# Interleaving the next slot's aggregation with the last eight u5 matmuls in a gated graph network

### What is the reference?

```python
h = x
for _ in range(3):
    a_in = a_out = einsum('nm,bmd->bnd', adj, h)
    av = concatenate([a_in, a_out], axis=-1)
    z = sigmoid(lin(av, w3_w, w3_b) + lin(h, u3_w, u3_b))
    r = sigmoid(lin(av, w4_w, w4_b) + lin(h, u3_w, u3_b))
    hv = tanh(lin(av, w5_w, w5_b) + lin(r * h, u5_w, u5_b))
    h = (1.0 - z) * h + z * hv
out = layernorm(x + h)
```

### Which lines change?

The aggregation block behind u5 is gone. A new function issues the 12 matmuls of u5 in their old order, and behind each of the last eight it issues one fp32 matmul of the next slot's aggregation. The signals keep their meaning: `c_done` comes with the last u5 matmul of each output half (the 6th and the 12th), `a_done` with the fourth aggregation matmul of each half.

```diff
+            def last_product_and_next_a(i, k):
+
+                s, t = where(k)
+                parts_of_a = [(c, b) for c in range(C) for b in range(GB)]
+                u5 = [(o, c, w, d) for o in range(C) for c in range(C) for w, d in PASSES]
+                ahead = len(u5) - len(parts_of_a)
+                for n, (o, c, w, d) in enumerate(u5):
+                    end = (c, w, d) == (C - 1, *PASSES[-1])
+                    mm = pe.matmul(ps_c[:, o, :], wt["u5"][:, w, c, o * P:(o + 1) * P], rh[:, d, c, :],
+                                   start=False, stop=end, skip_group_check=True)
+                    if end:
+                        mm.then_inc(c_done, 1)
+                    if n < ahead:
+                        continue
+                    half, b = parts_of_a[n - ahead]
+                    if b == 0 and t > 0:
+                        pe.wait_ge(tok_in[s][half], tok_in_by(i, t - 1))
+                    elif b == 0 and half == 0:
+                        pe.wait_ge(x_loaded[s], i * 16 + 16)
+                    state = x_in[s][:, b, half * P:(half + 1) * P] if t == 0 else tok[s][:, half, b, :]
+                    mm = pe.matmul(ps_a[:, half, b * N:(b + 1) * N], state, adj[:, :], start=True, stop=True)
+                    if b == GB - 1:
+                        mm.then_inc(a_done, 1)
+
             def slot(i, k, first, last):
...
                 pe.wait_ge(rh_lo_done, by_slot(i, k, 1))
-                for o in range(C):
-                    gate(ps_c, o, "u5", rh, False, True).then_inc(c_done, 1)
-
-                aggregate(*after(i, k))
+                last_product_and_next_a(*after(i, k))
```

### Where does the old version spend its time?

How to read it: one execution, slowest core, us unless ns; L and a number is a source line. 1 busy time by engine, 2 the same in 40 slices (tenths; PEclk the granted TensorE clock), 3 DMA queues, 4 the chain that set the end, 5 groups by cost and what they waited for, 6 DMA issues and landing times.

```text
span 1501.3 us, 21709 instructions
## 1 busy us (share of the span) xinstructions
PE 1483.8 (99%) x7328; PEld 1256.6 (84%) x7328; DVE 1198.8 (80%) x2163; ACT 842.0 (56%) x1354; POOL 61.0 (4%) x77
## 2 busy tenths in 40 slices
PE   8999999999999999999999999999999999999997
PEld 6888888888888888888888888888888888888886
DVE  6778878788787978878788787887888878788787
ACT  4555555555555555555555555555555555555554
POOL 0000001010000100001000010000100001000010
PEclk9999999999999999999999999999999999999999
DMA  4444544545445353544545454454544444444424
GB/s 156 113 92 105 127 111 103 123 95 136 102 115 123 94 143 84 124 114 103 135 98 121 105 111 125 105 132 100 119 110 108 122 108 115 116 108 125 86 57 113
DMA packets 520918, 168.18 MB, mean 112 GB/s; under 512 B 406592, under 2 KB 504000, under 8 KB 520896
## 3 DMA queue, kind: packets, MB, share of 16 engines
q1 hardware_dynamic: 520176, 166.33, 46.1%
q10 hardware_dynamic: 720, 1.58, 0.3%
HBM read 101.26 MB, written 66.58 MB: 112 GB/s over the span
## 4 chain that ended last, share of the span: by engine, by line
PE 98%; DVE 1%; DMA 0%; issue 0%; ACT 0%; POOL 0%; POOLq 0%; DVEq 0%; SPq 0%
PE ps_r L282 35%; PE ps_c L282 34%; PE ps_z L282 17%; PE ps_a L299 11%; DMA x_in<-x_tok 0%; DVE stats L640 0%; DVE cand L631 0%; DVE cand L628 0%; DVE stats L542 0%; DVE h L634 0%; DVE cand L491 0%; DVE a L461 0%; DVE y L534 0%; DVE cand L497 0%; DVE rh L461 0%
## 5 line engine op out<-in xcount | busy, mean ns | idle before, releaser
L491 DVE TENSOR_TENSOR cand<-cand,h 128x512 f32<-128x512 f32 x190 | 130.7, 688 | 233.6 <-ACT cand L377 233.6
L282 PE MATMUL ps_r<-feat,u_parts 128*128 128x512 f32 x1152 | 286.5, 397 | 0.0
L377 ACT ACTIVATE cand<-ps_c,gate_bias 128x512 f32<-128x512 f32 x190 | 130.8, 688 | 275.7 <-PE ps_c L282 275.7
L282 PE MATMUL ps_r<-a,w_parts 128*128 128x512 f32 (+1 forms) x1164 | 279.4, 389 | 0.3 <-DVE a L461 0.3
L282 PE MATMUL ps_z<-a,w_parts 128*128 128x512 f32 x1152 | 276.7, 389 | 0.0
L282 PE MATMUL ps_c<-a,w_parts 128*128 128x512 f32 (+1 forms) x1152 | 275.5, 388 | 0.6 <-issue 0.6
L282 PE MATMUL ps_c<-rh,u_parts 128*128 128x512 f32 (+1 forms) x1152 | 275.5, 388 | 0.0
L282 PEld LDWEIGHTS ps_r<-a,w_parts 128*128 128x128 f32 x1164 | 217.6, 188 | 46.6 <-DVE a L461 0.7
L282 PEld LDWEIGHTS ps_z<-a,w_parts 128*128 128x128 f32 x1152 | 216.3, 188 | 44.8
L282 PEld LDWEIGHTS ps_c<-a,w_parts 128*128 128x128 f32 x1152 | 215.5, 188 | 45.4 <-issue 1.0
L282 PEld LDWEIGHTS ps_c<-rh,u_parts 128*128 128x128 f32 x1152 | 215.5, 188 | 44.7 <-issue 0.4
(11 more groups left out here) (52 smaller groups left out, 1094.1 us busy)
## 6 DMA issues: line engine op xcount, KB each, us to landing
back<-turned SPq DMA_DIRECT2D x190, 256.0 KB, 2.6
tok<-back SPq DMA_DIRECT2D x512, 64.0 KB, 2.3
x_in<-x_tok SPq DMA_DIRECT2D x32, 512.0 KB, 3.9
h<-x_feat SPq DMA_DIRECT2D x31, 512.0 KB, 4.1
ytok<-back SPq DMA_DIRECT2D x248, 64.0 KB, 2.3
out<-y SPq DMA_DIRECT2D x31, 512.0 KB, 3.2
x_res<-x_tok SPq DMA_DIRECT2D x30, 512.0 KB, 4.6
raw_w<-w_t SPq DMA_DIRECT2D x2, 512.0 KB, 7.7
```

The source lines that it names most:

```text
L282: last = pe.matmul(ps[:, o, tokens], wt[name][:, w, c, o * P:(o + 1) * P], parts[:, d, c, tokens], start=begin and c == 0 and n == 0, stop ...
L377: nc.scalar.activation(cand[:, o, :], ps_c[:, o, :], ACT.Tanh, bias=gate_bias[:, 2, o:o + 1]).then_inc(tanh_done, 1)
L491: nc.vector.tensor_tensor(cand[:, c, :], cand[:, c, :], h_of(q[1])[:, c, :], ALU.subtract).then_inc(diff_done, 1)
```

### How fast was the old version?

| | before |
|---|---|
| median of 3 runs | 1502.29 us |
| profiled execution, its own time | 1503.12 us |
| its span | 1501.3 us |
| TensorE matmul (PE) busy | 1483.8 us (99%) |
| VectorE (DVE) busy | 1198.8 us (80%) |
| ScalarE (ACT) busy | 842.0 us (56%) |
| GpSimd (POOL) busy | 61.0 us (4%) |
| mean granted TensorE clock | 0.998 of full |
| share of TensorE in the chain that ended last | 98% |

### Faster or slower?

Run time went up by 8.4%.

The kernel took 1629.07 us, the median of 4 runs (1628.65 to 1629.81), against 1502.57 us before, now the median of 4 runs too: the ratio is 1.0839, with a 95% interval of 1.0826 to 1.0852. The change costs 126.5 us, or 1.33 us in each of the 95 slots that have a next aggregation.

The account below looks back on a forecast made before the run. TensorE bounded every 15.40 us slot; the new loop of chain 3.96, load 0.22, matmuls 10.67, fp32 1.50 and last u5 0.39 made 16.74 us. Over 95 slots: 1502 + 127 = 1629, taken as 1625 us, range 1590 to 1665.

Parts of the forecast that it names:

- TensorE bounds every slot, with little slack ahead of w4: TensorE's chain shows no gap, slots follow every 15.40 us; slack to w4's weight loads is only about 0.2 us.
- u5's end moves by seven fp32 matmuls, 1.50 us: End of u5's second half falls behind seven of eight fp32 matmuls, 0.22 us each, so about 1.5 us later.
- the chain from the tanh to the low part of `a` keeps its length, and is the tight one: From u5's end through half 1's tanh to VectorE's low part of `a`: about 3.95 us, 3.96 with its signal.
- the stall also exposes the weight load and the filling of the pipeline: At w4, TensorE must wait for `a`; the loop adds 0.22 us for the exposed weight load, slot 16.74 us.
- the exposed load: w4's weight load, no longer hidden once TensorE waits for the low part of `a`: 0.22 us a slot.
- the 48 matmuls of w4, w3, w5 and u5: Loop term on TensorE: 47 matmul starts of 0.227 us, 10.67 us, plus the last u5 matmul's 0.39 us.
- interleaving may hide a few loads: In u5 with fp32 matmuls among its own: a few fp32 loads may be hidden, so 1625 us instead of 1629.
- The sum without that term: Whole kernel: 1502 us plus 127 us, from 1.34 us in each of 95 slots, gives 1629 us.
- The way to no slowdown: Spread fp32 matmuls cost 0.11 us or less, wait exposes nothing: loop 15.5 us, near 1502 us; within 0.2% chance 0.02.
- the first half of the aggregation ready earlier: The gain is of no use: ScalarE and VectorE take that half only behind the tanh of half 1.

### Why was the prediction right?

The change costs 126.5 us. The main cause is that the product u5 ends later in its second half, and that the fixed order of ScalarE's and VectorE's work passes this on: first the tanh of that half, then VectorE's update, then the low part of `a` (the next slot's aggregation, split for the gates), for which the next slot's w4 waits. With seven of the eight fp32 matmuls in one block ahead of the last u5 matmul, so that this end is as late but nothing alternates, the kernel took 1628.0 us against 1629.1 for the change. With the change's TensorE program kept, and only ScalarE's and VectorE's work put in another order, it took 1506.9 us.

- **That TensorE bounds every slot, with little slack ahead of w4.** This held. Before, the low part of `a` was there only 0.24 us ahead of w4's weight loads, and TensorE's matmuls had waited 0.3 us for it in all; now they wait 95.3 us, 1.0 us in each of 95 slots.
- **That u5's end moves by seven fp32 matmuls, 1.50 us.** The mechanism held; the size was too small. Seven eighths of the block of 1.78 us are already 1.56 us, and in the trace the end moved by 1.61 us, 0.23 us for each. With four of the seven put back behind u5 the kernel took 1542.3 us, 0.91 us less a slot.
- **That the chain from the tanh to the low part of `a` keeps its length, and is the tight one.** It took 3.81 us against 3.86. With one VectorE step of 0.60 us taken out of it, into VectorE's idle time ahead of the difference of half 1, the kernel took 1571.8 us, 0.60 us less a slot.
- **That the stall also exposes the weight load and the filling of the pipeline.** This held, and the sizes came out right in the sum with some luck: 16.74 us a slot were forecast and 16.76 measured, while single terms were off both ways. From u5's end to the low part and its signal the forecast had 3.96 us, and the trace after has 3.97 to w4's start (762.94 to 766.91); but the rows of before give 3.89 us up to the end of the low part (749.05 to 752.94), not the 3.95 that was read. For the exposed load it had 0.22 us, and w4's twelve matmuls took 0.31 us more (3.03 against 2.72). The move of u5's end took 0.11 us more than forecast (1.61 against 1.50). Against these, the 48 matmuls of w4, w3, w5 and u5 were put at 10.67 + 0.39 = 11.06 us, and four times the 2.72 us that twelve take is 10.88.
- **That interleaving may hide a few loads, for which 4 us were taken off the sum.** This step missed. Nothing was hidden: one fp32r and one fp32 matmul in turn took 0.45 us, the 0.227 and 0.222 us that they take apart. With the change's TensorE program kept and the wait gone by the other order of ScalarE and VectorE, the kernel was 4.2 us slower than the one before (ratio 1.003, interval 1.0018 to 1.0043), not faster. The sum without that term, 1629 us, was the measured time.
- **The way to no slowdown,** fp32 matmuls at 0.11 us each or less and a stall that exposes nothing, failed in both of its conditions: they cost 0.23 us each, and w4 took 0.31 us more behind the stall. Its sum was also too low: seven at 0.11 us are 0.77 us, not 0.7, so even by it a slot comes to 15.6 us, 0.2 over the 15.40 of before, which is about 20 us in all and not "near 1502 us".

What the change wins, the first half of the aggregation ready earlier, was of no use in it, as foreseen, since ScalarE and VectorE took that half behind the tanh of half 1. The Trainium skill, "TensorE: Matmul & The Clock Gate", section "Architectural detail: the array is 16× 32×32, not 1× 128×128", states that the queues of VectorE and ScalarE are strictly first in, first out. For VectorE the trace agrees: it stood idle for 1.23 us ahead of the difference of half 1, while the new state of half 0, whose inputs were ready, stood behind it in the program. With this one step moved ahead of that difference the kernel took 1571.8 us, 57 us less.

TensorE's matmul busy time rose from 1483.8 to 1514.9 us with the same matmuls, so the rise is no added work. The Trainium skill, "Perfetto Trace Analysis", section "Identifying the Most-Contended Engine", states that the matmuls' busy share is not a good measure of how close TensorE is to its limit, and names the busy share of the weight loads as one of two to use instead. The trace agrees: the weight loads were busy for 1256.6 us before and 1250.4 after, and their share fell from 84% to 77% of the longer span, while the matmuls' fell only from 99% to 93%.

### What carries over to other kernels?

Before moving independent work between the parts of a product, find who waits for that product's last part and follow the chain back to the same engine: the moved work delays the chain's start and no longer covers it. An engine that is 99% busy can have 0.2 us of slack in each of 95 waits; sum the whole loop (chain, weight load, matmuls, filling) rather than the engine's own work. If the order has to stay, reorder the followers: what doesn't need the late part goes ahead of the wait for it. Here that gave back 122 of 126 us; whether the same order would also help the kernel before was not tried, and the change itself won nothing.

### What did the runs show of the hardware?

- Nothing of the fp32 matmuls of 128 columns was hidden behind fp32r matmuls of 512 columns: eight took 1.78 us as a block (0.22 each) and about 0.23 us each between the long ones. With nothing else in the way, u5's twelve matmuls with the eight fp32 ones among them took 4.53 us, against 4.50 for the two blocks one after the other.
- A stall of about 0.4 us on TensorE is nearly invisible as idle time in the matmul rows. With three fp32 matmuls ahead of u5's end the kernel lost 39.6 us; its matmuls showed 10.8 us idle ahead of w4, its weight loads 50.5 us of waits (44.9 + 5.6), and the matmuls' busy time was 29.8 us longer with the same matmuls.
- The idle gaps of 1.0 us in each slot did not lower TensorE's clock: the mean granted clock was 0.998 before and after, the higher of its two levels.
